# W1's first half loaded as row halves on two queues, and the first tile's features in two parts instead of three

**Profile.** One profiled execution on the slowest core, in us unless ns is written; L12 is line 12 of the kernel. 1 busy time (PEld: TensorE's weight loads), 2 busy tenths in 40 slices (PEclk: granted clock), 3 DMA queues, 4 the chain that ended last, 5 costly groups with the idle time before them and its releaser, 6 DMA issues.

```text
span 486.2 us, 7369 instructions
## 1 busy us (share of the span) xinstructions
PE 480.1 (99%) x2360; PEld 405.8 (83%) x2360; DVE 342.5 (70%) x592; ACT 167.5 (34%) x291; POOL 159.9 (33%) x154
## 2 busy tenths in 40 slices
PE   9999999999999999999999999999999999999996
PEld 9899988888888888888888888888888888888885
DVE  2787799799768985799889625833785484542576
ACT  4652733242113222353324223322433373342321
POOL 4583699964443344677970000000000000000000
PEclk9999999999999999999999999999999999999999
DMA  8999737600690049523920391087022000000000
GB/s 216 331 265 279 215 84 187 180 0 2 140 207 0 0 110 275 158 84 102 272 40 1 81 232 35 0 178 167 0 61 112 16 1 1 0 0 0 1 1 2
DMA packets 31636, 49.06 MB, mean 101 GB/s; under 512 B 2764, under 2 KB 11128, under 8 KB 31608
## 3 DMA queue, kind: packets, MB, share of 16 engines
q1 hardware_dynamic: 20368, 31.94, 25.9%
q10 hardware_dynamic: 11240, 16.78, 14.5%
HBM read 48.70 MB, written 0.01 MB: 100 GB/s over the span
## 4 chain that ended last, share of the span: by engine, by line
PE 93%; DMA 2%; SPq 2%; DVE 2%; ACT 1%; issue 0%; DVEq 0%; ACTq 0%
PE ps L547 29%; PE ps L548 29%; PE ps L549 29%; PE ps L573 3%; PE ps L574 3%; DMA h<-in_L_rec_W_dram 2%; SPq L271 1%; SPq L248 1%; DVE sum_in L958 0%; PE ps L625 0%; DVE st L900 0%; ACT x_raw L533 0%; DVE w_hl L768 0%; PE ps L659 0%; ACT w_hl L408 0%
## 5 line engine op out<-in xcount | busy, mean ns | idle before, releaser
L547 PE MATMUL ps<-x_hl,w_hl 128*128 128x512 f32 (+1 forms) x576 | 211.1, 366 | 1.3 <-POOL x_hl L380 1.2
L548 PE MATMUL ps<-x_hl,w_hl 128*128 128x512 f32 (+1 forms) x576 | 210.5, 365 | 0.0
L549 PE MATMUL ps<-x_hl,w_hl 128*128 128x512 f32 (+1 forms) x576 | 210.4, 365 | 0.0
L547 PEld LDWEIGHTS ps<-x_hl,w_hl 128*128 128x128 f32 x576 | 108.6, 189 | 19.5 <-issue 1.8
L549 PEld LDWEIGHTS ps<-x_hl,w_hl 128*128 128x128 f32 x576 | 108.6, 189 | 17.5
L548 PEld LDWEIGHTS ps<-x_hl,w_hl 128*128 128x128 f32 x576 | 108.6, 189 | 17.3
L414 ACT CAST x_hl<-xT 128x512 fp32r<-128x512 f32 (+1 forms) x96 | 55.9, 585 | 149.4 <-PE ps L549 76.8
L731 DVE TENSOR_TENSOR x_hl<-xT,x_hl 128x512 fp32r<-128x512 f32 (+1 forms) x89 | 63.2, 711 | 47.0 <-ACT x_hl L414 45.2
L369 POOL TENSOR_TENSOR xT<-xT,x_hl 128x512 f32<-128x512 f32 x32 | 43.5, 1358 | 36.1 <-DVE x_hl L731 36.1
L363 POOL TENSOR_TENSOR w_hl<-h,w_hl 128x512 fp32r<-128x512 f32 x33 | 50.0, 1520 | 15.2 <-ACT w_hl L408 14.5
L414 ACT CAST x_hl<-h 128x512 fp32r<-128x512 f32 (+1 forms) x48 | 26.4, 550 | 81.8 <-PE ps L574 73.2
(11 more groups left out here) (106 smaller groups left out, 376.6 us busy)
## 6 DMA issues: line engine op xcount, KB each, us to landing
h<-in_L_rec_W_dram SPq DMA_DIRECT2D x48, 256.0 KB, 6.6
x_raw<-in_r_x_dram SPq DMA_DIRECT2D x12, 1024.0 KB, 10.1
x_raw<-in_r_x_dram ACTq DMA_DIRECT2D x12, 1024.0 KB, 16.2
x_raw<-in_r_x_dram SPq DMA_DIRECT2D x8, 256.0 KB, 9.1
x_raw<-in_r_x_dram ACTq DMA_DIRECT2D x8, 256.0 KB, 10.4
x_raw<-in_L_rec_W_dram SPq DMA_DIRECT2D x1, 2048.0 KB, 9.1
x_raw<-in_r_x_dram ACTq DMA_DIRECT2D x8, 128.0 KB, 8.0
x_raw<-in_r_x_dram SPq DMA_DIRECT2D x8, 128.0 KB, 9.0
```

What stands on the lines that cost most here:

```text
L547: pe.matmul(acc, w_hi_ap, x_hi_ap, start=start, stop=False)
L548: pe.matmul(acc, w_hi_ap, x_lo_ap, start=False, stop=False)
L549: return pe.matmul(acc, w_lo_ap, x_hi_ap, start=False, stop=stop)
```

**Starting point.**

| what | before |
|---|---|
| median of 3 runs | 487.36 us (486.99 to 487.67) |
| profiled execution, its own time | 487.89 us |
| its span in the profile | 486.2 us |
| PE busy | 480.1 us (99%) |
| DVE / ACT / POOL busy | 342.5 / 167.5 / 159.9 us |
| chain that ended last | PE 93%, DMA 2%, SPq 2%, DVE 2%, ACT 1% |
| PE's waits in the first 110 us | POOL x_hl L380 1.2 us in two waits; POOL ones L332 1.1 us |
| issues in the first 60 us, W1 by SPq | 28 of 256 KB, 6.9 us to landing (median) |
| x by SPq, of 256 KB | 8, 9.1 us to landing |
| x by ACTq, of 256 KB | 8, 10.4 us to landing |
| granted TensorE clock | 1.00 in every stretch |

**Computes.**

```python
gram = jnp.einsum('bnd,bmd->bnm', x, x)
pairs = gram[:, _IU, _JU]                      # 496 pairs i < j
flat = x.reshape(x.shape[0], -1)               # 2048 x 2048
h = _batchnorm(jax.nn.relu(flat @ W1 + b1), g1, beta1)    # W1: 2048 x 1024
h = _batchnorm(jax.nn.relu(h @ W2 + b2), g2, beta2)       # W2: 1024 x 512
hof = h @ W3 + b3                              # W3: 512 x 64
inter = jnp.concatenate([hof, pairs], axis=1)
return inter @ Wc + bc
```

**Change tried.** The first half of W1's columns, sixteen k-tiles of 128 rows, is no longer loaded as 16 DMAs from SyncE. Each tile is now two DMAs of 64 rows (128 KB), one from SyncE and one from ScalarE, and all waits on these tiles count two DMAs. The first tile's features come in two parts of eight k-tiles, where they came in parts of four, four and eight; both queues issue the part's quarters at the same place among the W1 tiles. Runs of x inside a row grow from 512 to 1024 bytes in the first half of the k-tiles. ScalarE issues its halves of W1 two at a time between its casts of k-tiles 0 to 6, its quarters of the second part behind k-tile 2, and its quarters of the second 256 samples behind k-tiles 8 and 11 (before, behind 6, 7 and 8). The load of Wc for the pairs moves from behind W1's tile 8 to behind tile 12, and there are 20 warm-up matmuls instead of 22.

```diff
--- before.py
+++ after.py
@@ -56,19 +56,19 @@
 V_B = TILES + 1
 V_END = V_B + TILES
 LAG = HL_SLOTS
-WARM_UP = 22
+WARM_UP = 20
 NC = NF * (NF - 1) // 2
 C_AT = KT - 6
-X_PART1_AT = 3
-X_PART2_AT = 8
+X_PART1_AT = 8
 PAR_AT = 5
-WC_AT = 8
+WC_AT = 12
 W_AHEAD, W_LEAD = 4, 3
 RELU_AT = 2
-X_HALF1_AT = 6
+ACT_W1 = {0: (3, 4), 1: (5, 6), 2: (7,), 3: (8, 9), 4: (10, 11), 5: (12, 13), 6: (14, 15)}
+ACT_PART = {2: (0, 1), 8: (1, 0), 11: (1, 1)}
 LEFT_AT = 5
 LEFT, RIGHT = slice(0, NT // 2), slice(NT // 2, NT)
-PARTS = ((0, 4), (4, 8), (8, KT))
+PARTS = ((0, KT // 2), (KT // 2, KT))
 PART_OF = [i for i, (lo, hi) in enumerate(PARTS) for _ in range(lo, hi)]
 TURNED_EARLY = KT // 2
 QUAD = P // TILES
@@ -240,6 +240,11 @@
             lo, hi = PARTS[PART_OF[k]]
             return W1[P * lo:P * hi, 0:HALF].rearrange("(a t e) n -> t a e n", t=hi - lo, e=DK)[k - lo]
 
+        def load_w1_rows(eng, k, side):
+
+            eng.dma_start(w_stage(0, k)[P // 2 * side:P // 2 * (side + 1), :],
+                          w1_rows(0, k)[NF // 2 * side:NF // 2 * (side + 1)]).then_inc(w_loaded[k], 16)
+
         def load_part(eng, half, part, quarters):
 
             lo, hi = PARTS[part]
@@ -270,16 +275,13 @@
                     sp.wait_ge(w_lo, w * KT + k - W_STAGE + 1)
                 sp.dma_start(w_stage(w, k), w1_rows(w, k)).then_inc(w_loaded[k], 16)
 
-            load_w1(0, 0)
+            load_w1_rows(sp, 0, 0)
             load_part(sp, 0, 0, (0, 1))
             for k in range(1, X_PART1_AT):
-                load_w1(0, k)
+                load_w1_rows(sp, k, 0)
             load_part(sp, 0, 1, (0, 1))
-            for k in range(X_PART1_AT, X_PART2_AT):
-                load_w1(0, k)
-            load_part(sp, 0, 2, (0, 1))
-            for k in range(X_PART2_AT, KT):
-                load_w1(0, k)
+            for k in range(X_PART1_AT, KT):
+                load_w1_rows(sp, k, 0)
                 if k == WC_AT:
                     sp.dma_start(wc_pairs, Wc[HO:HO + NC, :].rearrange("a o -> o a").to_broadcast([P, NC])
                                  ).then_inc(c_loaded, 16)
@@ -356,7 +358,7 @@
 
             def lo_of_w1(w, k):
 
-                pool.wait_ge(w_loaded[k], 16 * (w + 1))
+                pool.wait_ge(w_loaded[k], 16 * (w + 2))
                 pool.wait_ge(w_hi, w * KT + k + 1)
                 if w:
                     pool.wait_ge(pe_steps, (W_FROM[w] - 1) * KT + k + 1)
@@ -396,13 +398,16 @@
 
         @block.scalar
         def _(act):
+            load_w1_rows(act, 0, 1)
             load_part(act, 0, 0, (2, 3))
 
             act.wait_ge(pool_set, 1)
             act.copy(warm[:, :], ones[:, 0:1])
+            for k in (1, 2):
+                load_w1_rows(act, k, 1)
 
             def hi_of_w1(w, k):
-                act.wait_ge(w_loaded[k], 16 * (w + 1))
+                act.wait_ge(w_loaded[k], 16 * (w + 2))
                 if w:
                     act.wait_ge(pe_steps, (W_FROM[w] - 1) * KT + k + 1)
                 act.copy(w_hl[:, k, 0, :], w_stage(w, k)).then_inc(w_hi, 1)
@@ -468,10 +473,10 @@
 
             for k in range(KT):
                 hi_of_w1(0, k)
-                if k in (0, 2):
-                    load_part(act, 0, 1 + k // 2, (2, 3))
-                if X_HALF1_AT <= k < X_HALF1_AT + len(PARTS):
-                    load_part(act, 1, k - X_HALF1_AT, (2, 3))
+                for kw in ACT_W1.get(k, ()):
+                    load_w1_rows(act, kw, 1)
+                if k in ACT_PART:
+                    load_part(act, *ACT_PART[k], (2, 3))
                 hi_of_x(0, k, True, slice(0, HB), first=True)
             reload_x(act, 1, 1, (2, 3), x_first, HALVES[0])
             for k in range(KT):
@@ -762,7 +767,7 @@
                 for k in range(KT):
                     if k + 1 < KT:
 
-                        dve.wait_ge(w_loaded[k + 1], 16)
+                        dve.wait_ge(w_loaded[k + 1], 32)
                         dve.wait_ge(w_hi, k + 2)
                         dve.wait_ge(w_lo, k + 1)
                         dve.tensor_tensor(w_hl[:, k + 1, 1, :], w_stage(0, k + 1),
```

**Predicted.** The prediction took the latest step that still waits for data, k-tile 10 at 24.70 us, as the bound; -2.2 (waits) + 1.2 (later first step) + 0.3 (ScalarE's issues) = -0.7 us gave 486.7 us, range 485.3 to 488.3.

**Outcome.** The kernel now needs 1.7% more time.

| what | before | after |
|---|---|---|
| median | 487.51 us (4 runs) | 496.39 us (4 runs, 495.1 to 497.48) |
| profiled execution: its own time, span | 487.89, 486.2 us | 496.01, 494.3 us |
| x's first part has landed (first turn of x by DVE) | 6.33 us | 10.18 us |
| first step of TensorE | 8.11 us | 11.62 us |
| last step that waits | k-tile 10 at 24.70 us | k-tile 8 at 29.90 us |

The ratio is 1.0173 (95% interval 1.0134 to 1.0212): the change made the kernel slower, by 8.9 us in the medians, where 0.7 us less was forecast.

What follows compares the result with a forecast made beforehand.

Steps and rivals of the forecast that it cites:

- What bounds the kernel there: Up to the latest step still waiting for data, loads set the time; from k-tile 10's step at 24.70 us TensorE does.
- 2.2 us of waits: Before k-tile 10's step: it could come at 22.5 us but comes at 24.70, from late W1 and x; credited -2.2 us.
- The charge of 0.3 us for ScalarE's issues: Behind each of ScalarE's first casts: two DMA issues, 1.04 us a pair, mostly covered by slack; charged +0.3 us.
- The first step 1.2 us later: TensorE's first step slips from 8.11 to 9.3 us, as it needs 0.5 MB more of x; charged +1.2 us.
- 1.6 us had been estimated: Delay of x's larger first part, with longer runs and two even queues; first cast of x from 6.81 to near 8.4 us.
- 2.5 us given as the bound from the rate: Delay of x's first part if its 0.5 MB more came at the 201 GB/s of the first 10 us.
- Two even queues: At the load of x's first part: with longer runs, even queues were to cut its delay from 2.5 to 1.6 us.
- The strongest way to the other side: At the start: x's first part lands 2.5 us later and ScalarE's issues add 1.0 us, giving 488.7 us.
- the second term: In the 488.7 us case: ScalarE's issues hold two more steps by 0.5 us each, 1.0 us in all.

**Why the prediction was wrong.**

The main cause: the change gives ScalarE half of every W1 tile to load and puts these issues between its casts. ScalarE works through its instructions in order, and its first cast of x waits for x's first part until 10.66 us. So its halves of W1's tiles 5 and on, and its quarters of x's second part, are issued from 10.66 us on, behind what SyncE had issued ahead. They moved only from 18 us on (ScalarE's queue: 0.01 MB from 12 to 18 us), while SyncE's queue alone moved 169 GB/s (both had moved 331 before), and TensorE waited for tile 5 until 23.45 us and for tile 8 until 29.90 us. With ScalarE's halves of tiles 5 to 7 and its quarters of the second part issued before that cast, and those of the later tiles two k-tiles sooner, the kernel took 490.11 us in place of 496.39 us, against 487.51 us before the change. With SyncE's next loads held back instead, ScalarE's half of tile 5 landed 5.9 us after its issue in place of 10.1, but the kernel took 496.32 us, as the wait moved on to tile 8. Issuing late is not the whole story of the row halves: with them alone (492.35 us) the first wait was for a quarter of x that ScalarE had issued near 6.1 us, ahead of its first cast of x, and that took 10.2 us to land.

Point by point:

- **What bounds the kernel there: right.** The prediction said that only what happens before the last step that waits can move the end. The second tile of the batch begins 8.1 us later than before (64.98 to 56.89 us), and the spans differ by 8.1 us.
- **That the change would take most of 2.2 us of waits away: this is the step that failed.** The 2.2 us were what TensorE lost before up to its last waiting step. The prediction had counted bytes that stand ahead of a tile (Wc, longer runs of x) and not when ScalarE gets to issue. Between the first step and the one of k-tile 8 TensorE lost 6.8 us. The waits do go away when the issue order is mended: with ScalarE's loads issued early, no gap of 0.3 us was left behind the first step. They go away with the two parts of x alone as well, W1 whole and from SyncE.
- **The charge of 0.3 us for ScalarE's issues: too small, and the lesser kind of cost.** It priced the time that issues take from casts (a pair is 1.04 to 1.20 us). That cost was there: ScalarE's casts of x for the second and third k-tile stood 0.58 and 0.85 us behind its issues, and these two steps came 0.5 and 0.35 us late, 0.8 us in sum. What counted more was the reverse: casts that wait for data hold back the issues behind them. ScalarE issued nothing from 5.99 to 10.66 us.
- **The first step 1.2 us later: mis-sized, it was 3.5 us.** x's first part landed at 10.18 us (6.33 before), 3.9 us later, where 1.6 us had been estimated and 2.5 us given as the bound from the rate. With the two parts of x alone it landed at 9.01 us, with the row halves alone at 7.95 us: +2.7 and +1.6 us. The estimate took longer runs and even queues to be faster and left out that the halves delay x as well. Up to 10 us the queues were indeed even (SyncE's 1.01 MB, ScalarE's 0.94 MB), but the rate was 195 GB/s, no higher than the 201 before.
- **"Two even queues": not kept up.** SyncE ran ahead, so its queue was alone at work from 12 to 18 us; and all that it loads there now lies in partitions 0 to 63. It moved 169 GB/s in the six us (331 before, both queues). With the tiles' even rows on one queue and the odd ones on the other, SyncE's queue alone moved 223 GB/s in 12 to 15 us, where it had moved 172, and the kernel took 492.75 us. The issue order is still the larger of the two: mended alone it gave back 6.3 us, the spread alone 3.6 us, and they overlap.
- **The strongest way to the other side, 488.7 us, took 2.5 us more for x**, which landed 3.9 us later (2.7 us with the two parts of x alone), and again only issue time for the second term. With the two parts of x alone the kernel took 489.38 us.
- **The clock** was not in the prediction. In the kernel after it was granted at 0.50, the lower of the two levels (1.2 GHz), in 24 to 27 us, after the waits around 20 to 23 us; the steps slowed by it led up to the wait for tile 8, so little of it shows in the end. With SyncE's next loads held back it was at 0.59 in 30 to 33 us, behind the last wait, and from the step of k-tile 8 to the second tile of the batch that kernel took 1.5 us longer than as changed. With the two parts of x alone it was at 0.50 in 12 to 15 us, with nothing behind to wait for: 16 matmuls against 26 in the next 3 us, a bit over 1 us of that kernel's 1.7.

**What to carry to other kernels.**

When loads move to a queue whose engine also computes, look first at what that engine waits for ahead of each issue: an issue behind a cast that waits for data inherits that wait, and here it landed later still behind what the other queue had issued meanwhile (10.1 us in place of 5.9). Put such issues ahead of the first waiting instruction; that was worth 6.3 us here. And when two queues share a tile, cut it so that each one's rows reach the lower and the upper partitions, since one queue will at times run alone; that was worth 3.6 us. The two together were not run, and neither brought the kernel back to its time before.

**What the runs showed of the hardware.**

- A queue alone at work on partitions 0 to 63 moved 172 GB/s in 12 to 15 us, with all 16 engines counted as busy; with even and odd rows in place of lower and upper halves it moved 223 GB/s there. One queue alone with whole tiles of 128 rows moved 385 GB/s in 9 to 12 us. With both queues filled, the lower and upper halves together moved 310 GB/s. The DMA share was over 100% in all four, so a busy share says nothing of the rate.
- An issued DMA may move nothing for long. ScalarE's half of tile 5 was issued at 10.66 us, and its queue moved 0.01 MB from 12 to 18 us, while SyncE's had earlier work. The Trainium skill, DMA: Bandwidth & Descriptors, section "Issuing engines are not separate DMA queues", states that DMAs of all issuing engines run on the same 16 engines and interleave; here none is seen in these six us, though both queues had loads issued. ScalarE's queue came back when SyncE's had moved some 2.4 MB since the start, both as changed (2.41 MB by 18 us) and with the rows spread (2.43 MB by 16 us). That fits a service in the order of issue over both queues, which is not shown, and one run speaks against it: with SyncE held back, ScalarE's half of tile 8 took 12.7 us to land, where SyncE's loads issued beside it took 8.6 us.
- TensorE's clock fell to the lower level after an idle time of 2.88 us ahead of the first step (two parts of x alone, 0.50 in 12 to 15 us) and not after one of 2.96 us (ScalarE's loads issued early, 1.00 there), so the length of the idle time alone did not tell.
